# Adding two chunks of exponentials by an accumulating transfer, so that the softmax sums take two products with ones

## What was changed

In batches 0 to 5 GpSimd issues, as soon as the second chunk's exponentials are written and the first chunk has been multiplied by the values, a transfer within SBUF that adds the second chunk's exponentials (125 x 1792 float32, 896 KB) onto the first's. The products with ones are then taken of chunk 0 (which holds the sum) and chunk 2 alone; both stand at the batch's end, behind the values of the batch after next. Batches 6 and 7 keep three products. A semaphore of its own counts the products with the values, and ScalarE's copy of the sums waits on that.

```diff
+def sums_done(b, c=None):
+    ahead = 2 * min(b, B - 2) + 3 * max(0, b - (B - 2))
+    if b < B - 2:
+        return ahead + (2 if c is None or c == 2 else 1)
+    return ahead + (3 if c is None else c + 1)
...
+            def add_exponentials(b):
+                pool.wait_ge(exp_done, 12 * b + 8)
+                pool.wait_ge(pv_done, 3 * b + 1)
+                if b > 0:
+                    pool.wait_ge(e_added, 16 * b)
+                pool.dma_start(e_v[:, 0, :, :], e_v[:, 1, :, :], accum_op=ALU.add).then_inc(e_added, 16)
...
+                if b < B - 2:
+                    add_exponentials(b)
                 weigh(b)
...
                 if g == 0 and b > 0:
-                    act.wait_ge(pvc_done, 3 * b + c - 2)
+                    act.wait_ge(e_summed, sums_done(b - 1, c))
...
             def copy_sums(b):
-                act.wait_ge(pvc_done, 3 * (b + 1))
+                act.wait_ge(pv_done, 3 * (b + 1))
...
             def invert(b):
-                dve.wait_ge(pvc_done, 3 * (b + 1))
+                dve.wait_ge(e_summed, sums_done(b))
...
             def weight_sums(b, c):
                 if c == 0 and b > 0:
                     pe.wait_ge(den_turned, b)
+                if c == 0 and b < B - 2:
+                    pe.wait_ge(e_added, 16 * (b + 1))
...
-                    if u == 9:
+                    if u == 9 and b >= B - 2:
                         weight_sums(b, 0)
...
                 weighted_values(b, 1)
-                weight_sums(b, 1)
+                if b >= B - 2:
+                    weight_sums(b, 1)
...
                 weighted_values(b, 2)
+                if b + 2 < B:
+                    values(b + 2)
+                    weight_sums(b, 0)
                 weight_sums(b, 2)
-                if b + 2 < B:
-                    values(b + 2)
```

More of the change, by code:

```diff
@@ L184, in layer @@
         x_in = [sem(f"x_in{t}") for t in range(NT)]
+        e_added = sem("e_added")
         id_in, wq_in, wo_in, wk_in, wv_in, gm_in, rows_in, mask_in = (
@@ L203, in layer @@
             sem(n) for n in ("mx_done", "mx_read", "max_h", "max_split", "mt_done", "max_copied"))
-        sc_done, exp_done, pvc_done, pv_copied, den_turned, den_inv, rec_done, o_done = (
-            sem(n) for n in ("sc_done", "exp_done", "pvc_done", "pv_copied", "den_turned", "den_inv", "rec_done", "o_done"))
+        sc_done, exp_done, pv_done, e_summed, pv_copied, den_turned, den_inv, rec_done, o_done = (
+            sem(n) for n in ("sc_done", "exp_done", "pv_done", "e_summed", "pv_copied", "den_turned", "den_inv",
+                             "rec_done", "o_done"))
         abs_done, mean_done, mean_copied, scale_done, mask_done, sign_done, signed, hat_done, rest_done, w_done = (
@@ L899, in weighted_values @@
                     to = slice(g * DH, (g + 1) * DH)
-                    pe.matmul(bank[PV][to, 0:RS], v_sb[0:KC, b % 2, c, to], e_v[:, c, g, :], start=(c == 0), stop=(c == NC - 1))
+                    last = pe.matmul(bank[PV][to, 0:RS], v_sb[0:KC, b % 2, c, to], e_v[:, c, g, :], start=(c == 0),
+                                     stop=(c == NC - 1))
+                last.then_inc(pv_done, 1)
             def weight_sums(b, c):
@@ L907, in weight_sums @@
                     last = pe.matmul(bank[DEN][to, 0:RS], ones[0:KC, 0:DH], e_v[:, c, g, :], start=(c == 0), stop=(c == NC - 1))
-                last.then_inc(pvc_done, 1)
+                last.then_inc(e_summed, 1)
             def group_means(n, halves=range(NM)):
@@ L1017, in _ @@
                 weighted_values(b, 2)
-                weight_sums(b, 2)
                 if b + 2 < B:
                     values(b + 2)
+                    weight_sums(b, 0)
+                weight_sums(b, 2)
             def gate_up(part, j):
```

## The program it belongs to

```python
# x: 8 x 112 x 512, context: 8 x 375 x 512; 16 query heads in 4 groups, head width 32
def layer(x, context, mask):
    q = (layernorm(x) @ Wq) / sqrt(32)
    k, v = context @ Wk, context @ Wv                      # 4 key/value groups
    scores = q . k + slope[head] * (key - query)           # masked where mask is False
    w = softmax(scores, axis=keys)                         # exp(..) / sum over 375 keys of exp(..)
    x = x + (w @ v) @ Wo
    return x + ffn(layernorm(x))                           # ternary weights, silu(gate) * up, rms norm, projection
```

## Baseline

| | before |
|---|---|
| median of 3 runs | 385.93 us (385.48 to 387.06) |
| the profiled execution's own time | 387.24 us |
| its span | 385.3 us |
| TensorE (PE) busy | 368.4 us, 96% of the span |
| VectorE (DVE) busy | 297.1 us, 77% |
| ScalarE (ACT) busy | 173.1 us, 45% |
| GpSimd (POOL) busy | 29.1 us, 8% |
| products with ones, 192 half passes | 22.6 us busy on PE |
| software DMA queue | 6.29 MB, 9.6% of the 16 engines' span |
| hardware DMA queue 1 | 22.58 MB, 20.9% |

### One profiled run, no edit

One profiled execution on the slowest core, in us unless ns is written; L12 is line 12 of the kernel. 1 busy time (PEld: TensorE's weight loads), 2 busy tenths in 40 slices (PEclk: granted clock), 3 DMA queues, 4 the chain that ended last, 5 costly groups with the idle time before them and its releaser, 6 DMA issues.

```text
span 385.3 us, 5485 instructions
## 1 busy us (share of the span) xinstructions
PE 368.4 (96%) x1962; PEld 185.4 (48%) x1962; DVE 297.1 (77%) x597; ACT 173.1 (45%) x312; POOL 29.1 (8%) x38
## 2 busy tenths in 40 slices
PE   6898999999999999998899999999999999899996
PEld 2656444646364646463244555556544444444342
DVE  1785778678797988857787889999968999999511
ACT  1313144565456546534366354467455554444100
POOL 4310000101010101010031000000000000100000
PEclk8999999999999999999999999999999999999999
DMA  8843980716767774040058000000000000000101
GB/s 242 296 141 78 188 213 25 165 49 167 166 173 152 180 152 112 23 113 2 1 74 145 2 1 0 2 1 0 3 0 2 0 0 2 2 27 29 54 29 54
DMA packets 27111, 29.52 MB, mean 77 GB/s; under 512 B 2566, under 2 KB 22182, under 8 KB 27084
## 3 DMA queue, kind: packets, MB, share of 16 engines
q1 hardware_dynamic: 22240, 22.58, 20.9%
q0 software_dynamic: 4176, 6.29, 9.6%
q10 hardware_dynamic: 668, 0.29, 0.3%
HBM read 23.42 MB, written 1.84 MB: 66 GB/s over the span
## 4 chain that ended last, share of the span: by engine, by line
PE 63%; issue 16%; DVE 13%; DMA 3%; ACT 2%; SPq 1%; POOL 0%; POOLq 0%; DVEq 0%
PE bank L1032 12%; PE bank L848 6%; PE bank L1075 6%; PE bank L926 5%; PE bank L864 5%; PE bank L885 5%; PE bank L900 5%; PE bank L907 5%; PE bank L826 4%; PE bank L813 4%; PE bank L887 4%; DVE wqo L743 3%; DVE ec_sb L749 2%; DMA x_sb<-x 2%; PE bank L915 2%
## 5 line engine op out<-in xcount | busy, mean ns | idle before, releaser
L1032 PE MATMUL bank<-q_part,w_sb 128*128 128x384 f16 (+1 forms) x512 | 99.8, 353 | 0.8 <-DVE w_sb L617 0.8
L558 DVE TENSOR_REDUCE row_max<-bank 128x1 f32<-128x375 f32 x112 | 57.7, 543 | 30.9 <-PE bank L864 30.1
L1032 PEld LDWEIGHTS bank<-q_part,w_sb 128*128 128x128 bf16 x512 | 50.0, 98 | 49.0 <-issue 1.3
L412 ACT ACTIVATE ec_sb<-bank 125x448 f32<-125x448 f32 x96 | 51.0, 545 | 36.7 <-PE bank L887 36.6
L425 ACT ACTIVATE w_scale<-bank 128x512 bf16<-128x512 f32 x48 | 26.3, 593 | 31.5 <-PE bank L915 31.5
L885 PE MATMUL bank<-kq_st 98*125 98x448 bf16 x96 | 35.1, 366 | 2.0 <-ACT ec_sb L412 1.1
L864 PE MATMUL bank<-kq_st 106*128 106x375 bf16 (+1 forms) x128 | 33.6, 329 | 1.9 <-DVE row_max L558 1.1
L887 PE MATMUL bank<-kq_st 106*125 106x448 bf16 x96 | 33.9, 353 | 0.0
L1075 PE MATMUL bank<-w_sb,ec_sb 128*128 128x512 bf16 x128 | 28.1, 379 | 0.6 <-DVE ec_sb L749 0.6
L471 ACT ACTIVATE q_part<-bank 128x384 f32<-128x384 f32 (+1 forms) x32 | 17.3, 542 | 24.4 <-PE bank L1032 24.3
L418 ACT ACTIVATE w2abs<-w_sb 128x1024 bf16<-128x1024 bf16 x24 | 25.2, 1048 | 4.4 <-DVE w_hat L603 4.4
(11 more groups left out here) (90 smaller groups left out, 478.5 us busy)
## 6 DMA issues: line engine op xcount, KB each, us to landing
ec_sb<-ctx_t SPq DMA_DIRECT2D x8, 750.0 KB, 4.8
kq_st<-q_part SPq DMA_DIRECT2D x48, 112.0 KB, 3.4
kq_st<-k_part SPq DMA_DIRECT2D x48, 93.8 KB, 3.3
w_sb<-w_gu POOLq DMA_DIRECT2D x4, 1024.0 KB, 10.3
w_sb<-w_proj POOLq DMA_DIRECT2D x1, 2048.0 KB, 15.7
x_sb<-x SPq DMA_DIRECT2D x7, 256.0 KB, 8.8
out<-wqo SPq DMA_DIRECT2D x7, 256.0 KB, 2.0
wqo<-wq SPq DMA_DIRECT2D x1, 1024.0 KB, 10.9
```

What stands on the lines that cost most here:

```text
L412: act.activation(e_v[:, c, g, :], bank[SC[u % 2]][0:KC, 0:RS], ACT.Exp).then_inc(exp_done, 1)
L558: dve.tensor_reduce(row_max[:, i:i + 1], bank[MX[i % 3]][:, 0:NKEY], AX_X, ALU.max).then_inc(mx_read, 1)
L1032: last = pe.matmul(bank[to][:, 0:width], w_gu_v[:, j // JM, c, col:col + P], x2t[:, half, c, first:first + width], start=(c == 0 and half ...
```

## Expected

The prediction took TensorE as the bound in the attention batches: 15 us of stall lost against 5 us of products won, 10 us net, giving 395.5 us, between 382 and 407 us; chance of slower by over 0.5%: 0.75.

## Measured

Run time went up by 8.5%.

| | before | after |
|---|---|---|
| median | 385.8 us (385.48 to 387.06) | 418.66 us (417.17 to 420.14) |
| ratio to before | | 1.0845, 95% interval 1.0798 to 1.0892 |
| span of the profiled run | 385.3 us | 416.8 us |
| PE busy | 368.4 us, 96% | 373.8 us, 90% |
| mean granted clock of PE | 0.996 | 0.971 |

The changed kernel is 8.5% slower. A chunk's product with ones is eight of these half passes. A quarter of them is gone, yet PE's busy time has grown: the remaining ones take 23.0 us together where all of them took 22.6 us, and the two kinds of score products take 72.7 us instead of 69.0 us.

The account below looks back on a forecast made before the run.

Parts of the forecast that it names:

- At most 5 us won, all on the path, from 0.89 us per product: TensorE, batch's end: dropping one product with ones in each of six batches saves 6 x 0.89, at most about 5 us.
- A window of about 7.2 us from the issue to the need: Second chunk's exponentials complete near 138.6, values end near 145.9: the addition has about 7.2 us before it stalls TensorE.
- 9.6 us for the addition, from the weight loads' two sizes: GpSimd's software queue: 5.4 us per 1024 KB plus 4.9 us fixed, so 896 KB added takes an estimated 9.6 us.
- the forecast's other side: Addition at plain loads' rate, some 5.7 us, lands before the need; products' 5 us kept, 381 us; over 0.5% faster: 0.18.
- Weight loads ahead of it in batches 2 to 4 push it later: Software queue: weight load issued at 131.77 lands near 142.1; the addition behind it, 4.7 us more, lands near 147.
- The restacking shares the engines and pushes the addition later: Keys and queries for the batch after next, restacked when scores end, share DMA engines and delay the addition; no size given.
- 2.5 us of stall per batch, 15 us in all: TensorE waiting for the addition before the products with ones: 2.5 us in each of six batches, 15 us lost.

## Review

### Why the prediction was wrong

The direction was right; the size was not: 10 us more were forecast (395.5 us, at most 407), and the kernel took 33 us more (418.66 against 385.8 us).

**The main cause.** The addition keeps the DMA engines at work (busy 0.89 of the time in the window of one) for about 11.5 us at the end of each of six batches. What TensorE needs next from transfers comes late: the summed exponentials themselves and, where nothing waits for these, the transposed row maxima and the restacked queries. Behind the idle time TensorE also runs at the lower clock. Without the addition, every other change kept, the kernel took 388.99 us beside 387.85 us for the kernel before (ratio 1.0019, interval 0.9988 to 1.005). One batch shows the sum: it took 24.26 us from first score to first score, and 18.79 us without the addition. Of the 5.47 us between them, 3.64 us are idle time of TensorE before the products with ones, 1.50 us is that these two take 3.14 instead of 1.64 us at the lower granted clock, and 0.26 us is the same in the first scores of the batch (1.49 instead of 1.23 us). The five whole batches with an addition took 121.54 us, and 95.99 us without it, 5.1 us more each, so about 31 us for six; the spans of the two profiles differ by 32.3 us (416.8 and 384.5 us). The other engines' own work did not slow down beside the transfer: VectorE was busy 297.3 us against 297.1 us in the kernel before, ScalarE 173.5 against 173.1 us.

**It is not the products' wait alone.** With the addition sent to a spare place and no product waiting for it, the kernel took 428.04 us (ratio 1.1088). TensorE waited 14.1 us in all for restacked queries and 12.2 us for the row maxima instead. With dummy products filling most of the stall it took 416.07 us (1.0718), and again waited for the restacked queries, 7.1 us in all. Taking away one wait leaves the next, with the same origin: the issue of three restacking transfers took 6.79 to 7.47 us beside the addition in the changed kernel, and 1.84 to 1.87 us when it was held back until the addition had landed. By what mechanism the issue is held up, no run shows.

**Step by step:**

- *At most 5 us won, all on the path, from 0.89 us per product.* This step failed. The product of the second chunk stood where TensorE would otherwise wait for VectorE's row maxima. Leaving only that product out of the kernel before gave 386.17 against 387.1 us (ratio 0.9986, interval 0.9952 to 1.0019), and a wait of 0.47 us appeared ahead of the transpose of the maxima. PE looked 96% busy with hardly a gap, yet at this place VectorE's result was ready only 0.16 us before TensorE used it: in the trace before, the negated maxima were written by 142.99 + 0.17 = 143.16 us, and their transpose started at 143.32 us (a line of VectorE's timeline and one of TensorE's).

```profile
142.99 0.17 DVE L566 SCALAR_TENSOR_TENSOR neg_max<-row_max,neg_max 128x14 bf16<-128x14 f32 x1
143.32 0.22 PE L877 MATMUL bank<-id,neg_max 128*28 128x128 bf16 x1
```

- *A window of about 7.2 us from the issue to the need.* It was 7.85 us (160.54 to 168.39) in one batch. Close; the 0.6 us more hid part of the next miss.
- *9.6 us for the addition, from the weight loads' two sizes.* This step failed too. It took 11.5 us in the median, and 10.6 us in a batch where only the 7 KB of row maxima were issued beside it. The term was too small by about 2 us. (The profile's rows count the same bytes as 875 KB where the forecast put 896; with that its sum would have been 9.5 us.) As a plain copy the same transfer landed in 6.5 us in the median, so the adding itself makes about 5 us. Nor would a transfer that quick have brought the 381 us of the forecast's other side: with the plain copy the kernel took 394.31 us. The Trainium skill's page "DMA: Bandwidth & Descriptors", section "Anatomy of one DMA — SWDGE (gpsimd) path", gives a fit of 2.0 us plus the bytes over 436 GB/s, by which 875 KB would take an estimated 4.1 us; this case's plain copy with 6.5 us (beside the restacking), and still more the addition with 11.5 us, differ from it, and the measurement decides.
- *Weight loads ahead of it in batches 2 to 4 push it later.* Not seen: all six additions took 11.3 to 11.8 us.
- *The restacking shares the engines and pushes the addition later.* The larger effect ran the other way. With the restacking held back, the addition still took 10.5 us; with both together, the issue of three restacking transfers took 7.46 us, against 1.84 us in the same batch of the kernel before. The Trainium skill says on the same page, in "Issuing engines are not separate DMA queues", that transfers issued from different engines run on the same 16 DMA engines and interleave. The trace agrees as far as it shows this: beside one transfer of GpSimd's, that group of SP's took 7.46 us, and in the run with the spare place ScalarE's 7 KB of row maxima, issued at 143.50, let TensorE start only at 150.82.
- *2.5 us of stall per batch, 15 us in all.* It was 3.4 us, 20.5 us in all. And the clock was left out: after the idle time the granted clock was 0.50, and the work behind it took 1.76 us longer in the batch told above, about 1.7 us in the mean of the five whole batches. The Trainium skill's page "TensorE: Matmul & The Clock Gate", section "Part 1: The HAM clock gate", describes such a gate that passes fewer clock pulses when the engine has not been busy; the granted clock of 0.50 behind 3.64 us of idle time agrees with it.

With the gain at nil, 3.4 us of stall and 1.7 us of clock, six batches give 31 us. The terms that carried the error are thus the gain that was not there (5 us), the stall (5 to 6 us too small) and the clock (10 us, not counted).

### What to carry to other kernels

A full engine is not proof that a product taken from it saves its time: look which other engine's result is used next, and how long before the use it was ready; here the margin was 0.16 us and the product 0.75 us. A transfer that moves work off a busy engine is priced by its own landing time at its own size and kind, and by what its queue neighbours need at that moment: the adding turned 6.5 us into 11.5 us, and the small transfers behind it were on the path. And a stall on TensorE costs more than its length, because the work behind it may run at the lower clock: 3.64 us of idle time cost 5.4 us here.

### What the runs showed of the hardware

- A transfer that adds 875 KB within SBUF, float32, took 10.4 to 11.8 us to landing in every run that had it, and the same as a copy 6.5 us in the median (6.3 to 9.2).
- Beside such an addition, SP needed in the changed kernel 6.79 to 7.47 us to issue three transfers of 94 KB, against 1.84 to 2.01 us in the kernel before. With the addition sent to a spare place, TensorE waited for a transfer of 7 KB, issued on ScalarE's queue at 143.50, until 150.82; the addition, issued at 138.93 and landing in 11.6 us in the median, was over at about 150.5.
- Removing the products' wait on the addition made the kernel slower, 428.04 us (ratio 1.1088) against 418.66 us (1.0845). In one batch the idle time then came in two pieces, 1.72 and 2.01 us, and the granted clock was at 0.50 to 0.58 for the 6.6 us of scores and keys that followed.
